# Order of the three partial products within each chunk of x times W

## The edit

The second and third matmul of each chunk change places, and the flag that ends the accumulation goes with the last one. The stationary operand of a chunk went high, high, low and goes high, low, high; the moving operand went high, low, high and goes high, high, low. The first tile's scores, which have a function of their own, are as they were.

```diff
                 n = H if h == 0 else H + VP
                 for c in chunks:
-                    for part, w in ((0, 0), (0, 1), (1, 0)):
+                    for part, w in ((0, 0), (1, 0), (0, 1)):
                         mm = pe.matmul(y_half(k, h)[:, 0:n], xT[:, k % TRING, part, c, :], wc[:, c, w, h * H:h * H + n],
                                        start=(c == 0 and part == 0 and w == 0),
-                                       stop=(c == KC - 1 and part == 1), skip_group_check=True)
+                                       stop=(c == KC - 1 and w == 1), skip_group_check=True)
```

## What the kernel has to compute

```python
# x (4, 2048, 512), ctx (4, 77, 512), W (512, 512), all float32
def xattn(h, v):
    return softmax(einsum('bsd,bvd->bsv', h, v)) @ v
def ffn(h):
    low = up_aux @ (lora_up @ (lora_down @ down_aux))
    return einsum('bsi,oi->bso', h, W) + b + einsum('bsi,oi->bso', h, low)
x = x + tanh(g_xattn) * xattn(layernorm(x), ctx)
x = x + tanh(g_ffn)   * ffn(layernorm(x))
```

## The kernel as it stood

| | before |
|---|---|
| timed executions, median (lowest to highest) | 303.79 us (303.32 to 303.99) |
| span of the profiled execution, first to last instruction | 301.9 us |
| TensorE matmul (PE) busy | 296.4 us, 98% |
| TensorE weight load (PEld) busy | 282.9 us, 94% |
| VectorE / GpSimd / ScalarE busy | 229.9 / 224.5 / 182.8 us |
| chain of waits: share of PE | 97%, of which line 628 67% and 1% |
| mean granted TensorE clock | 0.998 of full speed |

### Profiler output for the unedited kernel

One profiled execution on the slowest core, in us unless ns is written; L12 is line 12 of the kernel. 1 busy time (PEld: TensorE's weight loads), 2 busy tenths in 40 slices (PEclk: granted clock), 3 DMA queues, 4 the chain that ended last, 5 costly groups with the idle time before them and its releaser, 6 DMA issues.

```text
span 301.9 us, 6508 instructions
## 1 busy us (share of the span) xinstructions
PE 296.4 (98%) x2074; PEld 282.9 (94%) x2074; DVE 229.9 (76%) x797; ACT 182.8 (61%) x538; POOL 224.5 (74%) x274
## 2 busy tenths in 40 slices
PE   7999999999999999999999999999999999999995
PEld 5799999999999999999999999999999999999994
DVE  2887787885887787788497788778877887787766
ACT  2775666563775666566465666566666665666661
POOL 3478877785687877777578877787778777877854
PEclk9999999999999999999999999999999999999999
DMA  7864655452786495456265578544445555444013
GB/s 196 330 200 142 246 208 210 143 179 101 250 263 214 154 260 180 172 210 211 84 185 201 210 242 298 191 161 153 170 170 211 210 208 186 160 157 167 35 69 139
DMA packets 16894, 56.39 MB, mean 187 GB/s; under 512 B 2134, under 2 KB 2406, under 8 KB 16861
## 3 DMA queue, kind: packets, MB, share of 16 engines
q1 hardware_dynamic: 16425, 55.19, 53.4%
q10 hardware_dynamic: 436, 0.80, 0.8%
HBM read 35.84 MB, written 16.78 MB: 174 GB/s over the span
## 4 chain that ended last, share of the span: by engine, by line
PE 97%; DVE 1%; issue 0%; POOL 0%; POOLq 0%; ACT 0%; DVEq 0%
PE y_ps L628 67%; PE y_ps L695 10%; PE a_ps L685 10%; PE y_ps L667 2%; PE c_ps L618 2%; PE y_ps L595 1%; PE a_ps L635 1%; PE y_ps L639 1%; PE c_ps L628 1%; PE a_ps L600 1%; PE y_ps L759 0%; PE y_ps L763 0%; PE y_ps L755 0%; PE y_ps L724 0%; PE c_ps L609 0%
## 5 line engine op out<-in xcount | busy, mean ns | idle before, releaser
L628 PE MATMUL y_ps<-wc,xT 128*128 128x256 f32 x1512 | 223.4, 302 | 0.0
L628 PEld LDWEIGHTS y_ps<-wc,xT 128*128 128x128 f32 x1512 | 209.4, 189 | 2.5 <-issue 0.5
L410 POOL TENSOR_TENSOR x_bias<-x,bias_g 128x512 f32<-128x512 f32 x63 | 81.5, 1294 | 57.9 <-DVE x L855 57.8
L396 POOL TENSOR_TENSOR xT<-xt_raw,xT 128x512 fp32r<-128x512 f32 x64 | 83.4, 1303 | 0.1
L503 ACT ACTIVATE expd<-y_ps,neg_max,rs 128x77 f32<-128x77 f32 x63 | 26.3, 418 | 79.5 <-DVE neg_max L841 79.5
L423 POOL TENSOR_TENSOR rs<-stat_eps,half_neg 128x2 f32<-128x2 f32 (+1 forms) x67 | 46.2, 689 | 5.2
L899 DVE SCALAR_TENSOR_TENSOR o_sb<-y_ps,rs,x_bias 128x512 f32<-128x512 f32 x63 | 46.8, 742 | 0.0
L517 ACT ACTIVATE squares<-x,x_nmean 128x512 f32<-128x512 f32 x63 | 44.7, 710 | 1.1 <-DVE x_nmean L863 1.1
L695 PEld LDWEIGHTS y_ps<-stacks,pT 110*128 110x128 f32 x254 | 39.2, 190 | 5.5
L830 DVE BATCH_NORM_STATS2 bn<-x_sb 128x6 f32<-128x512 f32 x64 | 43.8, 684 | 0.0
L855 DVE SCALAR_TENSOR_TENSOR x<-a_ps,x_sb 128x512 f32<-128x512 f32 x63 | 42.7, 678 | 0.8 <-PE a_ps L685 0.8
(11 more groups left out here) (94 smaller groups left out, 193.3 us busy)
## 6 DMA issues: line engine op xcount, KB each, us to landing
x_sb<-in_x SPq DMA_DIRECT2D x32, 512.0 KB, 4.4
xt_raw<-in_xt SPq DMA_DIRECT2D x31, 512.0 KB, 5.2
out<-o_sb SPq DMA_DIRECT2D x31, 512.0 KB, 3.0
stacks<-v_hi SPq DMA_DIRECT2D x2, 308.0 KB
w_all<-in_w SPq DMA_DIRECT2D x2, 256.0 KB, 6.6
stacks<-v_hi SPq DMA_DIRECT2D x2, 252.0 KB
stacks<-v_lo SPq DMA_DIRECT2D x2, 252.0 KB
stacks<-v_hi SPq DMA_DIRECT2D x2, 192.0 KB
```

What stands on the lines that cost most here:

```text
L396: pool.tensor_tensor(xT[:, k % TRING, 1, :, :], xt_raw[:, k % XRING // UNIT, k % UNIT, :, :], xT[:, k % TRING, 0, :, :].bitcast(F32), ALU. ...
L410: pool.tensor_tensor(x1_bias[:, q, :], x1[:, j, :], bias_g[:, :], ALU.add).then_inc(x1b_ready, 1)
L628: mm = pe.matmul(y_half(k, h)[:, 0:n], xT[:, k % TRING, part, c, :], wc[:, c, w, h * H:h * H + n], start=(c == 0 and part == 0 and w == 0) ...
```

## Measured

Run time went up by 0.51%.

The change makes the kernel slower by half a per cent: median 305.14 us against 303.68 us for the kernel before, ratio 1.0051 with a 95% interval of 1.0037 to 1.0065. The profiled execution took 304.98 us, its span is 303.2 us against 301.9 us before. A few executions of nearly every kernel, the one before included (306.73 us), take some 3 us longer than the rest; the medians hardly feel them, the ratios and their intervals do.

The account below looks back on a forecast made before the run. The prediction took TensorE's distance from matmul start to start to bound the kernel. No added work or waits, no saving from stationary repeats and none expected from moving ones summed to zero: 303.8 us, with 303.2 to 304.4 holding 8 times in 10.

Parts of the forecast that it names:

- TensorE bounds the kernel, and nothing was added to it: Matmuls of x's products: busy 223.4 us, no idle time before them; no instruction, column or wait added or removed.
- repeating the stationary operand saves nothing: Within each chunk: using the same stationary operand twice running saves nothing resolved; starts stay 0.12 us apart in the mean.
- 504 lost repeats for 308.8 us: All tiles, halves and chunks: each lost stationary repeat costs 10 ns, 5.0 us in all; slower by over 0.2%: chance 0.09.
- with the pitch so even over all orders I expect none. The sum is zero.: Matmul pairs in the chunks: no saving expected from a repeated moving operand, untested in the rows; total change zero.
- the term of the moving operand: Second matmul of a chunk reading the same block of W again: expected saving none, so zero.
- a range of 0.6 us to either side: Whole kernel's time: 303.2 to 304.4 us around 303.8 us, expected to hold 8 times in 10.

## Afterwards

### Why the prediction was wrong

**What set the time.** The change slowed the kernel from 303.68 to 305.14 us because TensorE reads the moving operand, the blocks of W, in another sequence of addresses, and with the blocks 2360 bytes apart that sequence streams more slowly: 4337 ns per tile (31 matmuls that work 128 rows) in place of 4313, in a stretch where the engine never waits and has its full granted clock of 1.00. W and x are each split into a high and a low part, and a chunk is three matmuls. A kernel with the moving sequence of the new order (high, high, low) and the stationary sequence of the old one (high, high, low) took 304.98 us and the same 4337 ns per tile. With two unused columns behind each block, which puts the blocks 2368 bytes apart, the new order is the faster one, 303.29 us against 304.71 us; with 64 unused bytes behind the last block, which move only what lies behind W, it stays the slower one, 305.50 us against 304.35 us. In all these kernels each chunk reads two high blocks and a low one, so a fixed price for each block would cancel between the two orders. The loss is one of the sequence of addresses, not of the order or its repeat as such.

**Right: TensorE bounds the kernel, and nothing was added to it.** The prediction said that what counts is the distance from one matmul's start to the next, and that no instruction, column or wait is added. There are 1512 matmuls and 1512 weight loads of x's products before and after, with no idle time before these matmuls, and the loss lies between the first and the last transpose of the loop, where TensorE is busy without a gap for 273.41 us before and 274.84 us after.

**Right: repeating the stationary operand saves nothing.** The prediction read equal distances with and without a repeat. A kernel with the stationary sequence of the new order (high, low, high) and the moving sequence of the old one (high, low, high), which leaves out the two mixed products to get there, took 303.53 us, and ten tiles 43.14 us against 43.13 us. The way that the prediction named as the strongest to be slower, 504 lost repeats for 308.8 us, therefore doesn't exist; the kernel did come out slower, but not by that way. That the stationary order changes nothing fits what the Trainium skill states in "TensorE: Matmul & The Clock Gate", section "Step-by-step: what each phase is for": the moving operand and the weight load have separate read ports, and loading the next weights takes no read bandwidth from the running matmul. The traces agree in so far as either sequence of weight loads gave the same mean tile to within a nanosecond, 4313 ns with the old moving sequence and 4337 ns with the new one; they don't show the ports.

**Wrong: "with the pitch so even over all orders I expect none. The sum is zero."** This is the step that failed. From five starts in the kernel before, the prediction read that each matmul starts 0.12 us after the last, whichever operand changes. It said itself that no pair of these rows had a repeated moving operand, thought there of a saving alone, and set the term of the moving operand to zero all the same. That term was a cost of 24 ns per tile, 1.5 us over 60 tiles. It isn't a price of the repeat either: with the blocks 2368 bytes apart the repeat stayed and the loss turned into a gain. That the addresses of the blocks could matter was not among the prediction's ways to be slower.

**Wrong tool for the size.** The distances were read from five starts rounded to 10 ns. The loss is 2 ns per 334-column matmul (153.1 to 155.1 ns on average), and 2 ns times some 700 such matmuls is 1.4 us. The starts that were read also lay in the 256-column half, whose distances stayed at 118 ns. Equal readings at that resolution bounded the change of the time at several microseconds, as the prediction's own estimate of 5.0 us for 10 ns said; a range of 0.6 us to either side needed distances over ten or twenty tiles, and those of the old order could not show the new one's. The range followed the spread of the timed executions, some tenths of a microsecond, which says nothing of a change of order; on the slow side it should have been wider.

**What stays open.** Why one sequence of addresses streams faster than another isn't shown. The effect isn't local to a pair: with the new order in the 334-column half alone the kernel took 305.54 us, and the 256-column matmuls, in their old order, took 14 ns more per tile. Nor do the addresses of W settle it alone: moving only what lies behind W halved the difference between the orders, from 0.25 to 0.13 us in ten tiles, and within the trace of the new order with the blocks 2368 bytes apart ten tiles took 43.18 us in an early stretch and 43.00 us later. The amount of DMA traffic doesn't show in the pace: before the change ten tiles took 43.13 us in two stretches with 213 and 184 GB/s, and after it 43.39 and 43.36 us with 213 and 183 GB/s. Whether accesses of the other engines have a part was not tested. Which part of the address counts, and whether it is the block's start or its end, was not resolved.

### What to carry to other kernels

In this kernel, where TensorE is busy throughout, order and layout of the moving operand were worth 0.1 to 0.6% although no instruction was added or removed. In one like it, try the orders together with the stride of the block, as the better order of one stride was the worse one of the other. Look for such differences over ten or more periods of the loop, never in single pitches. A result for one order holds for the addresses that it was measured with, those of the other operands included.

### What the runs showed of the hardware

- Distances between matmul starts were, before the change, 118 ns for 256 columns, 153 ns for 334 and 234 ns for 512, at a granted clock of 1.00, the level of 2.4 GHz. For these four-byte operands with a weight load each, that is some 0.45 ns per column (234 less 118, over 256 columns). The Trainium skill, "TensorE: Matmul & The Clock Gate", section "Back-to-back issue gap", gives the columns over 2.4 GHz and 2.5 ns for the gap of an isolated matmul at full clock; by it, as an estimate, 334 columns come to 141.7 ns. The measured 153.1 and 155.1 ns decide here.
- The stationary sequence leaves no trace in the pace: in kernels that exchanged it and kept the sequence of moving blocks the mean tile stayed at 4313 ns with the old moving sequence and 4337 ns with the new one. The mean hides a pattern: before the change single tiles alternated between 4306 and 4321 ns in the second half of the kernel.
- Changing the stride of the moving blocks from 2360 to 2368 bytes costs the old order 1.1 us (303.65 to 304.71 us), and the new order with it comes to 303.29 us, 1.85 us below the changed kernel's 305.14 us.
- The matmuls of the products of the tile before, whose code, order and addresses the change left alone, took part: these six took 946.4 ns of each tile before and 952.2 ns after.
